# One-hot planes built by comparing two 16-bit tensors, with the scaling, the counting and the last chunk rearranged

## The edit

A bf16 constant `plane_no` holds the numbers 0 to 63, each twice. A set of 64 planes is now written by 12 tensor_tensor compares of 11 x 64 x 2 elements (11 runs of two edges, against all plane numbers) instead of 64 tensor_scalar compares of 264 elements. VectorE scales chunks 0 to 3 (before 0 and 1) and ScalarE only 4 and 5. TensorE counts rounds 1 and 2 earlier among the experts, and ScalarE's list of work is reordered. For chunk 6, TensorE begins with each quarter as ScalarE scales it; for chunk 7, VectorE also adds in ScalarE's share, so that TensorE multiplies two parts and not three. The last chunk is added and sent in two halves, the second through another bank, and 16 instead of 12 filler matmuls stand ahead of the late chunks.

```diff
--- before.py
+++ after.py
@@ -84,8 +84,8 @@
 
 
 
-EARLY_V = range(2)
-EARLY = range(2, 6)
+EARLY_V = range(4)
+EARLY = range(4, 6)
 LATE = range(3 * GT // (CH // P), J)
 
 
@@ -153,6 +153,8 @@
         ident_u = sb("ident_u", [P, P])
         center = sb("center", [P, P])
         mean_m = sb("mean_m", [P, P])
+
+        plane_no = sb("plane_no", [P, HB, RUN], BF16)
         zero_b = sb("zero_b", [P, HC * HB], BF16)
         pbase = sb("pbase", [P, 1])
         plim = sb("plim", [P, 1])
@@ -258,6 +260,7 @@
         d_col, d_n, d_dup, d_a, d_b, d_idx, d_dump = (d_tmp[:, 3 * P + i:3 * P + i + 1] for i in range(7))
         d_idx = d_idx.bitcast(I32)
         d_count, d_z, d_prod, d_feat = d_key, d_dst, d_tmp[:, 0:HN], d_tmp[:, HN:2 * HN]
+        plane_i = prod[:, :, :, :].rearrange("p u e n -> p (u e n)")[:, 0:HB * RUN].bitcast(I32).rearrange("p (j k) -> p j k", k=RUN)
         d_ad, d_m, d_den = (sb(f"d_t{i}", [P, HEADS]) for i in range(3))
         d_num = sb("d_num", [P, HE, HALVES])
 
@@ -374,7 +377,7 @@
         s_d3 = sem("dense_target_steps")
 
         block = ctx.enter_context(nc.Block())
-        CONSTS = 23
+        CONSTS = 25
         WEIGHTS = 11
         MT = HW // P
         CB = HW // CH
@@ -496,11 +499,12 @@
                                 sp.dma_start(d_feat, feat_row_d[f:f + 1, i * HN:(i + 1) * HN].to_broadcast([P, HN])).then_inc(s_drow, 16)
 
             out_v = out.rearrange("b c h w -> c b (h w)")
-            for j in range(J):
+            for j in range(J + 1):
                 sp.wait_ge(s_o, j + 1)
-                b, n = divmod(j * CH, HW)
-                sp.dma_start(out_v[:, b, n:n + CH], x_sb[:, j * CH:(j + 1) * CH]).then_inc(s_st, 16)
-            sp.wait_ge(s_st, 16 * J)
+                at, width = (j * CH, CH) if j < J - 1 else ((J - 1) * CH + (j - J + 1) * CH // 2, CH // 2)
+                b, n = divmod(at, HW)
+                sp.dma_start(out_v[:, b, n:n + width], x_sb[:, at:at + width]).then_inc(s_st, 16)
+            sp.wait_ge(s_st, 16 * (J + 1))
 
         @block.gpsimd
         def _(pool):
@@ -515,15 +519,17 @@
             nc.gpsimd.memset(above[:, :, :], 0.0).then_inc(s_const, 1)
             nc.gpsimd.iota(p_i[:, :], [[0, 1]], base=0, channel_multiplier=1 << DLBIT).then_inc(s_const, 1)
             nc.gpsimd.iota(t_i[:, :], [[1, T]], base=0, channel_multiplier=0).then_inc(s_const, 1)
-            pool.wait_ge(s_const, 11)
+            nc.gpsimd.iota(plane_i, [[1, HB], [0, RUN]], base=0, channel_multiplier=0).then_inc(s_const, 1)
+            pool.wait_ge(s_const, 12)
             nc.gpsimd.affine_select(out=ident[:, :], in_=ident[:, :], compare_op=ALU.not_equal, fill=1.0, base=0,
                                     pattern=[[-1, P]], channel_multiplier=1).then_inc(s_const, 1)
             nc.gpsimd.tensor_copy(pbase[:, :], p_i[:, :]).then_inc(s_const, 1)
             nc.gpsimd.tensor_copy(t_f[:, :], t_i[:, :]).then_inc(s_const, 1)
+            nc.gpsimd.tensor_copy(plane_no[:, :, :], plane_i).then_inc(s_const, 1)
             for j in range(1, EXPERTS):
                 nc.gpsimd.memset(below[:, j, 0:j], 1.0).then_inc(s_const, 1)
                 nc.gpsimd.memset(above[:, j - 1, j:EXPERTS], 1.0).then_inc(s_const, 1)
-            pool.wait_ge(s_const, 20)
+            pool.wait_ge(s_const, 22)
 
             nc.gpsimd.tensor_tensor(center[:, :], ident[:, :], mean_m[:, :], ALU.subtract).then_inc(s_const, 1)
             nc.gpsimd.tensor_scalar(plim[:, :], pbase[:, :], float((1 << DLBIT) + 1), 0.0, ALU.add, ALU.add).then_inc(s_const, 1)
@@ -805,11 +811,11 @@
             count_hot(0)
             experts(1, 3)
             experts(2)
-            experts(3, 0, 2)
             count_hot(1)
-            experts(3, 2)
-            experts(4)
+            experts(3)
+            experts(4, 0, 2)
             count_hot(2)
+            experts(4, 2)
             mm(hist_ps, zero_b[:, :], zero_b[:, :], start=False, stop=True).then_inc(s_hist, 1)
             pe.wait_ge(s_tnl, 1)
             pe.wait_ge(s_full, 1)
@@ -819,27 +825,34 @@
 
 
             for j in range(J):
-                n = EXPERTS - 1 if j in LATE else EXPERTS
+                parts = {LATE[0]: (0, 1, 2), LATE[1]: (1, 2)}.get(j, range(EXPERTS))
                 if j in LATE:
                     if j == LATE[0]:
 
                         pe.wait_ge(s_lastvar, 1)
-                        for _ in range(12):
+                        for _ in range(16):
                             mm(bank[MIX_BANKS[J - 1]][:, 0:P], ident[:, :], ident[:, :], start=True, stop=True)
                     pe.wait_ge(s_mixv, LATE.index(j) + 1)
                 if j in EARLY_V:
                     pe.wait_ge(s_mixve, j + 1)
                 elif j in EARLY:
                     pe.wait_ge(s_mixe, j - EARLY[0] + 1)
-                else:
-                    pe.wait_ge(s_mixa, j - LATE[0] + 1)
-                    if j > LATE[0]:
-                        pe.wait_ge(s_mixp, j - LATE[0])
+                elif j == LATE[1]:
+                    pe.wait_ge(s_mixp, 1)
                 if j == 2:
                     pe.wait_ge(s_Y, T)
                 for q in range(QT):
-                    for i in range(n):
-                        last = mm(bank[MIX_BANKS[j]][:, q * P:(q + 1) * P], acc[j % ACCS][:, i, q, :], ident[:, :], start=(i == 0), stop=(i == n - 1))
+                    if j == LATE[0]:
+                        pe.wait_ge(s_mixa, q + 1)
+                    to = MIX_BANKS[j]
+                    if j == J - 1 and q >= QT // 2:
+
+                        pe.wait_ge(s_o, 1)
+                        to = MIX_BANKS[0]
+                    for i in parts:
+                        last = mm(bank[to][:, q * P:(q + 1) * P], acc[j % ACCS][:, i, q, :], ident[:, :], start=(i == parts[0]), stop=(i == parts[-1]))
+                    if j == J - 1 and q == QT // 2 - 1:
+                        last.then_inc(s_tr, 1)
                 last.then_inc(s_tr, 1)
 
         @block.scalar
@@ -1036,7 +1049,7 @@
                     t = QT * j + q
                     for e in scaled_by(True, j):
                         last = A(acc[j % ACCS][:, e, q, :], Y[:, t, e * C:(e + 1) * C], ACT.Copy, scale=gate[:, t, e:e + 1])
-                last.then_inc(s_mixa, 1)
+                    last.then_inc(s_mixa, 1)
 
             act.wait_ge(s_small, SMALLS)
 
@@ -1049,18 +1062,18 @@
             hidden(2, 1, 2)
             relayout(0)
             hidden(2, 2, EXPERTS)
+            weights(0)
             hidden(3, 0, 1)
             outputs(2)
-            weights(0)
             hidden(3, 1, EXPERTS)
             hidden(4, 0, 1)
             outputs(3)
-            hidden(4, 1, 3)
+            hidden(4, 1, 2)
             relayout(1)
-            hidden(4, 3, EXPERTS)
+            weights(1)
+            hidden(4, 2, EXPERTS)
+            hidden(5, 0, 1)
             outputs(4)
-            weights(1)
-            hidden(5, 0, 3)
             act.wait_ge(s_flag, 1)
             full = act.value_load(flag[0:1, 0:1], min_val=0, max_val=1)
             with act.If(full):
@@ -1069,33 +1082,23 @@
                     A(d_z, d_z, ACT.Exp).then_inc(s_de, 1)
             own_exp()
             finish_exp(0)
-            hidden(5, 3, EXPERTS)
+            hidden(5, 1, EXPERTS)
+            finish_gate(0)
             hidden(6, 0, 1)
             outputs(5)
+            relayout(2)
             hidden(6, 1, 2)
-            finish_gate(0)
-            relayout(2)
-            hidden(6, 2, 3)
-            scale_early(2, 0)
             weights(2)
-            hidden(6, 3, EXPERTS)
+            hidden(6, 2, EXPERTS)
             hidden(7, 0, 1)
             outputs(6)
-            scale_early(2, 1)
-            hidden(7, 1, 2)
-            scale_early(2, 2)
             finish_exp(1)
-            hidden(7, 2, 3)
-            scale_early(2, 3)
+            hidden(7, 1, 3)
+            relayout_last(1)
             hidden(7, 3, EXPERTS)
-            scale_early(3, 0)
-            relayout_last(1)
+            finish_gate(1)
+            weights_last(1)
             outputs(7)
-            finish_gate(1)
-            scale_early(3, 1)
-            weights_last(1)
-            scale_early(3, 2)
-            scale_early(3, 3)
             scale_early(4, 0)
             scale_early(4, 1)
             scale_early(4, 2)
@@ -1340,31 +1343,25 @@
                 V.tensor_reduce(flag1[:, :], flags[:, :], AX.X, ALU.max).then_inc(s_full, 1)
 
 
-            def pause(j, made):
-
-                if j % 8 == 7:
-                    chain(made)
-
-            def values(a, r):
-                return a[:, r * OC:(r + 1) * OC].rearrange("p (c b k) -> p c b k", c=HC, k=RUN)
-
-            def plane(a, j):
-                return a[:, :, :, j, :].rearrange("p b c k -> p c b k")
-
-            def one_hots_lo(r, j0=0, j1=HB):
+            def one_hots(out, a, r):
+
+                v = a[:, r * OC:(r + 1) * OC].rearrange("p (c b k) -> p c b k", c=HC, k=RUN)
+                n = 11
```

(40 more changed lines are left out.)

## The program it belongs to

```python
x = x + _L0_conv_ref(_ln_c(x), L0_conv_W, L0_conv_b)      # similarity convolution
...
h = (x_flat @ W_gat).reshape(M, HEADS, NUM_EXPERTS)
e = leaky_relu(a_src[src] + a_dst[dst])                    # one logit an edge and head
alpha = softmax of e over the edges of one target
agg = segment_sum(h[src] * alpha, dst)
scores = layernorm(agg).reshape(M, HEADS, NUM_EXPERTS).mean(1)
topk_s, topk_i = top_k(scores, 2); w = softmax(topk_s)
for ei in range(NUM_EXPERTS):
    g = where(topk_i == ei, w, 0).sum(-1)
    out = out + g[..., None] * (gelu(x @ W1[ei] + b1[ei]) @ W2[ei] + b2[ei])
```

## The kernel as it stood

| what | before |
|---|---|
| median of 3 runs (lowest to highest) | 383.18 us (381.81 to 384.3) |
| the profiled execution: time, span | 384.25 us, 382.5 us |
| TensorE busy (share of the span) | 349.0 us (91%) |
| VectorE busy | 317.9 us (83%) |
| ScalarE busy | 229.2 us (60%) |
| GpSimd busy | 200.3 us (52%) |
| chain that ended last, by engine | VectorE 40%, GpSimd 35%, issue 12%, TensorE 6% |

### One profiled run, no edit

One profiled execution on the slowest core, in us unless ns is written; L12 is line 12 of the kernel. 1 busy time (PEld: TensorE's weight loads), 2 busy tenths in 40 slices (PEclk: granted clock), 3 DMA queues, 4 the chain that ended last, 5 costly groups with the idle time before them and its releaser, 6 DMA issues.

```text
span 382.5 us, 6697 instructions
## 1 busy us (share of the span) xinstructions
PE 349.0 (91%) x2074; PEld 234.0 (61%) x2074; DVE 317.9 (83%) x1353; ACT 229.2 (60%) x454; POOL 200.3 (52%) x207
## 2 busy tenths in 40 slices
PE   5889989999999999988999999999899928989955
PEld 3735455556565644544768765975767525579955
DVE  0399999999997999997991799899895939787794
ACT  3477858687878786734241275435736636999640
POOL 3132254554534230212787877777777777776021
PEclk9999999999999999997799999999999987999989
DMA  5950000000047000012011100110011100122003
GB/s 201 424 163 3 0 1 2 1 3 0 0 75 103 3 1 0 2 22 16 9 8 9 9 9 7 11 8 8 8 10 10 8 8 7 9 11 63 30 1 137
DMA packets 14523, 13.38 MB, mean 35 GB/s; under 512 B 8716, under 2 KB 12564, under 8 KB 14103
## 3 DMA queue, kind: packets, MB, share of 16 engines
q1 hardware_dynamic: 10390, 11.64, 10.8%
q0 software_dynamic: 4096, 1.32, 5.5%
HBM read 10.42 MB, written 2.52 MB: 34 GB/s over the span
## 4 chain that ended last, share of the span: by engine, by line
DVE 40%; POOL 35%; issue 12%; PE 6%; DMA 4%; ACT 1%; POOLq 0%; ACTq 0%; DVEq 0%; SPq 0%
POOL G L600 35%; DVE work L1201 7%; DVE work L1197 6%; DVE work L1139 6%; DVE work L1135 6%; DVE half_k L1135 2%; DVE work L1257 2%; PE bank L842 1%; DMA work<-cold_d 1%; DVE work L1390 1%; PE bank L650 1%; DVE work L1249 1%; PE bank L658 1%; PE bank L665 1%; DMA x_sb<-in_x 1%
## 5 line engine op out<-in xcount | busy, mean ns | idle before, releaser
L600 POOL DMA_INDIRECT G<-feat_d,slot_s x128 | 135.6, 1060 | 46.3 <-issue 38.7
L964 ACT ACTIVATE hid<-bank,b_sb 128x512 f32<-128x512 f32 x64 | 42.7, 692 | 67.1 <-PE bank L707 66.9
L707 PE MATMUL bank<-xc,w_sb 128*128 128x512 f32 (+1 forms) x128 | 65.0, 638 | 9.8 <-ACT hid L964 9.8
L719 PEld LDWEIGHTS bank<-w_sb,hid 128*128 128x128 f32 x512 | 62.3, 197 | 14.2 <-issue 10.6
L763 PE MATMUL bank<-work 128*128 128x512 f32 x128 | 66.4, 602 | 3.5 <-POOL work L541 1.9
L719 PE MATMUL bank<-w_sb,hid 128*128 128x128 f32 x512 | 64.4, 282 | 2.6 <-ACT hid L964 2.6
L928 ACT ACTIVATE work<-bank 128x512 f32<-128x512 f32 x64 | 38.3, 600 | 19.3 <-PE bank L755 18.4
L707 PEld LDWEIGHTS bank<-xc,w_sb 128*128 128x128 f32 x128 | 22.6, 201 | 33.2 <-ACT hid L964 20.5
L1358 DVE TENSOR_SCALAR work<-both_b 128x264 bf16<-128x264 bf16 x192 | 33.1, 348 | 11.6 <-PE bank L729 10.7
L933 ACT ACTIVATE work<-work 128x512 f32<-128x512 f32 x64 | 40.1, 628 | 0.0
L1364 DVE TENSOR_SCALAR work<-both_b 128x264 bf16<-128x264 bf16 x192 | 33.3, 350 | 0.8
(11 more groups left out here) (239 smaller groups left out, 582.0 us busy)
## 6 DMA issues: line engine op xcount, KB each, us to landing
work<-in_L_ffn_edge_index SPq DMA_DIRECT2D x2, 2048.0 KB, 14.4
x_sb<-in_x SPq DMA_DIRECT2D x4, 512.0 KB, 15.2
G<-feat_d,slot_s POOLq DMA_INDIRECT x128, 2.8
out<-x_sb SPq DMA_DIRECT2D x8, 256.0 KB, 2.2
work<-cold_d SPq DMA_DIRECT2D x8, 192.0 KB, 4.7
w_sb<-in_L_ffn_W SPq DMA_DIRECT2D x1, 512.0 KB
w_sb<-in_L_ffn_W SPq DMA_DIRECT2D x2, 256.0 KB
feat_d<-F SPq DMA_DIRECT2D x1, 280.0 KB, 6.4
```

Of the source, the lines that this page charges most:

```text
L600: pool.indirect_dma_start(out=G[:, g * S + i, :], out_offset=None, in_=feat_d[:, :], in_offset=bass.IndirectOffsetOnAxis(ap=slot_s[:, g, i ...
L707: mm(bank[f][:, :], w1_sb[:, e, f * P:(f + 1) * P], xc[:, bass.ds(j * CH, CH)], start=True, stop=True).then_inc(s_hid, 1)
L719: last = mm(bank[2 + q][:, (e - 1) * C:e * C], hid[:, (e - 1) % 2, f, q * P:(q + 1) * P], w2_sb[:, e - 1, f, :], start=False, stop=(e == E ...
L964: A(hid[:, e % 2, f, :], bank[f][:, :], ACT.Gelu, bias=b1_sb[:, e, f:f + 1]).then_inc(s_gelu, 1)
```

## Expected

The prediction took GpSimd's queue of 128 gathers as the bound: 383.2 - 4.5 (queue ending sooner) - 1.3 (gain at the end) = 377.4 us, 8 times in 10 between 371.5 and 383.5.

## Timing with the edit

Change in run time: +2.2%.

The changed kernel takes 391.61 us (median of 5 runs, 390.5 to 394.44) against 383.03 us for the kernel before beside it: a ratio of 1.0222, with a 95% interval of 1.0183 to 1.0262. It is slower by about 8.6 us. The profiled span is 392.7 us, against 382.5 us: the profiled execution of the changed kernel, 394.44 us, is the longest of its five, so differences between the two traces add up to 10.2 us and not to 8.6.

What follows compares the result with a forecast made beforehand.

Steps and rivals of the forecast that it cites:

- What bounds the end: End of the kernel: GpSimd's queue of 128 gathers bounds it, ending 4 to 5 us sooner, with all behind it moving along.
- The pace of the compares: VectorE's planes: 0.8 us per 1,408-element compare, 9.6 us a set against 11.34, saving about 10 us over six sets.
- the gather beside the compares: GpSimd beside the new planes: 1.3 to 1.35 us a gather, so 43 gathers lose 4 us, not 8.
- way to slower: Each gather waits out half a 0.8 us compare: 1.65 us each, queue 6.5 us later, 388 us; slower given 0.16.
- Scaling by VectorE: Chunks 2 and 3: VectorE gives back 5 us for scaling them, for which it has idle time.
- The last chunks: At the end: fewer late TensorE matmuls, starting about 0.5 us sooner, against one more VectorE add; about 1.3 us gained.

## Afterwards

### Why the prediction was wrong

The main cause of the 8.6 us is that the new compares, written without a pause, hold up GpSimd's gathers: 1.60 us a gather beside them, against 1.41 us beside the old planes. With the new compares alone the kernel before took 387.27 us (ratio 1.0129), with only the planes (and their pauses) put back the changed kernel took 386.41 us (1.0102 instead of 1.0222). The rest, about 0.55% to 0.85%, goes with the changed order of TensorE's counts and ScalarE's list; its size is less certain, as the intervals just overlap. With the orders and the planes put back the kernel took 382.85 us (1.0017).

1. What bounds the end. The prediction took GpSimd's queue of 128 gathers, with the last logits behind it, as the bound. For the kernel before that was right, and with the new compares but the old orders it still held: the last logits waited 2.09 us for the last gathered rows. In the changed kernel it did not hold. The last gather started at 356.80 instead of 351.68 us, but its rows had been laid out by 362.81 us, 2.7 us before the last logits began; these waited for the third store (VectorE's add of chunk 2), and that for TensorE. The slower gathers reach the end there through group 1, the second of the four groups of 32, for whose rows ScalarE waits ahead of the experts' Gelus: followed back from the end, the chain of work meets the gathers only at 272.36 us, with the last rows of this group.

2. The pace of the compares. The estimate was 0.8 us for 1,408 elements and 9.6 us a set; the trace has 0.806 and 9.67 us, where the old sets took 11.34 us. VectorE did get its 10 us over six sets. But the estimate does not follow from its own source: 512 elements in 0.63 us, at twice the pace, make 0.87 us for 1,408 and 10.4 us a set. That it came so close is in part luck. In the Trainium skill, "VectorE: DVE Perf Modes", the section "Mode 2×_1P" has a tensor_tensor make two results a cycle for 16-bit tensors of unit step. This trace agrees that the pace about doubles, with 0.57 ns an element against 1.23 ns in the f32 tensor_tensor of 512 (0.63 us).

3. The step that failed: the gather beside the compares. The prediction expected 1.3 to 1.35 us a gather, less than the 1.41 us beside the old planes, because f32 tensor_tensors let a gather pass in 0.94 us at one place and slowed others to 1.2 us at most (one at 314.99 us in the same trace took 1.43). Measured were 1.60 us, in every one of the three stretches of planes. So the 58 us of planes held 58 / 1.60 = 36 gathers, each 0.36 us over the 1.24 us of a gather alone: they cost the queue 13 us, where the old planes cost it 8 (48 gathers, 0.17 us each) and 4 were expected. From first to last gather it took 178.1 instead of 173.4 us, and it ended 5.1 us later where it was to end 4.5 us sooner. What the prediction read as the price of the old compares, 1.41 us, was the step from one of their pauses to the next: each gather beside them ended 0.09 us after the first compare behind a pause began. The change took these pauses out, and the prediction did not weigh that. The prediction did name such a hold-up as its way to slower, with 1.65 us a gather and 388 us in all, but gave slower only 0.16. That is nearly what came with both orders put back and the compares kept, 388.44 us; that the totals agree so well is in part chance, as the last gather there started 4.5 us later than before and not 6.5, and the 1.3 us of gain at the end that the 388 allows for did not show.

4. What the hold-up is. The same planes by compares of 384 elements instead of 1,408 made one gather last 24.36 us, until a stretch of 88 compares was over, and the kernel 443.12 us. The amount of data was the same, so that is not what slows the gathers: GpSimd waits while VectorE's instructions run, and when it gets in differs by how they are issued. Beside the old compares a gather ended behind every pause. Without pauses, beside 1,408-element compares one ended with every second compare, and beside 384-element ones hardly any before the stretch was over. How much of the 1.60 us is the two-tensor operation and how much the missing pauses is open: no run puts pauses among the new compares. In the Trainium skill, "SBUF — State Buffer", the section "Who interferes with whom" says that a VectorE instruction with two SBUF inputs contends with a GpSimd instruction that reads SBUF, and calls the port pair that they share an exclusive lock. The trace agrees that a gather can be shut out fully: 24.36 us. The same section says that an original probe saw tensor_copy stall DMA, but not tensor_tensor; here the measurement decides: beside a stream of tensor_tensors the DMA issues of GpSimd do stall (1.60 us a gather, and 24.36 us for one).

5. The step that was left out: the orders. The prediction gave the earlier counts and ScalarE's new list no price. In the new list the layout and exponentials of a gather group stand ahead of more of the experts' Gelus. ScalarE waited 11.45 us for group 1 there (2.87 us before), and 3.16 us for its logits (0.19 before); the experts ended 12.8 us later, at 353.9 us instead of 341.1; and because VectorE adds chunks 0 to 2 ahead of the last logits, the late transposes held these up to 365.47 us. These 12.8 us are not the orders' alone. With only the orders put back the transposes began at 345.85 us and the last logits at 359.55 us; with only the planes put back, at 345.58 and 357.10 us. The two causes feed each other in the trace, as slower gathers are just what the new list waits for; in the times they come out about additive (1.0166 and 1.0102 against 1.0222, from 1.0017).

6. Scaling by VectorE, priced at 5 us of idle time that costs nothing: right, as far as the run with planes and orders put back shows (1.0017, with an interval that holds 1). That run has the changes to the last chunks too, so a small cost of the one and a small gain of the other could cancel in it.

7. The last chunks, priced at 1.3 us of gain. From the start of the last logits to the end of VectorE's last add it took 388.12 - 365.47 = 22.65 us, against 378.88 - 355.24 = 23.64 us before: 1.0 us less, near the estimate. But from there to the end of the span it took 4.58 us instead of 3.62 us, and the gain was gone. The second half of the chunk was added right behind the first, so the two smaller transfers went out one right after the other at the end; they took 2.4 us to land (median), where a whole chunk takes 2.2 us. That is 0.2 of the 1.0 us; what the rest is was not isolated.

### What to carry to other kernels

An engine made faster by wider instructions can be a loss if another engine's work has to wait out those instructions: look at what runs beside them on GpSimd, above all a queue of indirect DMAs that bounds the end, and price its slowdown first. A pause that looks like waste on one engine may be what lets the other one in: here each gather beside the old planes ended right behind one, though no run put pauses into the new ones. A wait set ahead of other work in an engine's list costs all that stands behind it, so a list that was fitted to one arrival time has to be fitted anew when the arrivals move. When a change bundles several parts, put back each cause with what belongs to it: one half of an order alone (ScalarE's list without TensorE's counts) took 404.24 us, and told nothing of the bundle.

### What the runs showed of the hardware that was not expected

A stream of 16-bit tensor_tensor compares holds up GpSimd's gathers by the way it is cut into instructions, not by the amount of its data. With 1,408 elements (0.806 us) each, a gather started every 1.60 us, two compares apart; with 384 elements (23.73 / 88 = 0.27 us) each, one gather lasted 24.36 us, until the whole stretch of 88 was over. Beside the tensor_scalar planes of 264 elements (0.177 us) a gather took 1.41 us, one to each eight compares, and ended right behind the pause after them. Beside f32 tensor_tensors and reductions it took mostly 0.94 to 1.2 us, plus 0.30 us between gathers.
